# Scores staged in two groups of head pairs, a paced side network, and products on a tile of zeros as TensorE's first work

## The chip, the cores and the metric

The kernel runs on one Trainium2 chip, on 8 cores at once. Each core computes the first layer whole, for all 2048 tokens; the second layer's softmax attention and its experts are split, 256 tokens to a core. The metric is the device time of the slowest core in microseconds (us).

## The reference, cut to what matters

Two layers, each attention plus a feed-forward part on the same normalised input. The change lies in the first layer:

```python
x = L0_attn_x                       # (1, 2048, 128)
xn = layernorm(x)
qkv = xn @ Wqkv + bqkv              # 16 heads of 8
scores = einsum('bthd,bshd->bhts', q, k / sqrt(8)) + causal_mask
context = einsum('bhts,bshd->bthd', softmax(scores), v)
attn = context @ Wout + bout
h = bitlinear(xn, w_fc) + gate * (xn @ v.T @ fast_b.T @ u.T)   # 128 -> 512
ffn = bitlinear(relu(h) ** 2, w_proj)                          # 512 -> 128
x = x + attn + ffn
# the second layer: linear attention and softmax attention, then 8 experts, top 2
```

`bitlinear` rounds its weights to -1, 0, 1 times a scale.

## The kernel before, in words

**Front (`layer0_front`).** The tokens come in four chunks of 512. VectorE (DVE) takes statistics and normalises, TensorE (PE) transposes, and a projection gives q or k of one chunk. There are eight such units (`PROJECTED`): q of chunk 3, k of chunks 3, 0, 1, 2, and later q of 2, 1, 0. To keep precision each unit is split into three bf16 parts by ScalarE (ACT) and DVE. SyncE (SP) writes the parts to DRAM (`write_parts`, three DMAs) and loads them back as rows in score order (`stage_parts`, two DMAs, one for each half of the 128 partitions). The last three units are split while attention already runs (`split_late`, from the list `between`, by unit number).

**Attention (`attention`).** A job is one chunk of queries `cq` and one set `j` of four heads, which is two of the eight head pairs. There are 16 jobs, four for each chunk, chunk 3 first. A job needs its row maxima before its scores: "max" units (PE L799, with L809 for the mask), each reduced by DVE (L996). Thirty of them make job 0. Then come a transpose of the maxima ("turn", L815), a small DMA by SP, and the scores (L857), exponentials on ACT (L928) and products with the values (L879), four score instructions to a group. The maxima of the next job run beside the scores of this one. A finished job is moved by ACT (L949) and divided ("norm", L820, DVE L1025); four jobs of a chunk are transposed ("flip", L825) and projected ("proj", L842).

**Network.** The feed-forward part is 32 entries beside attention: for each chunk four "up" products (L890, ACT L938, squared on POOL L972) and four "down" products (L896, ACT L943, added to x on POOL L978). Its weights are transposed by the units "fc" (L829, L830) and "pr" (L834).

**Order.** All engines follow one list of events that `Plan.merge` makes when the program is written. It is a greedy planner: at each step it takes the kind of work whose modelled time has come. `arrives` holds the times at which it believes each chunk's q and k, and the weights of "fc" and "pr", to be there. The network is taken when no scores can run, or in long gaps.

Of the kernel before, what the change touches and what calls it, by code (L numbers as in the profile page):

```python
# [13 lines left out]
P = 128  # L14
# [7 lines left out]
CH = 512  # L22
# [66 lines left out]
def write_parts(sp, parts_dram, parts, runs, stored):  # L89

    place = 0
    for part, rising, count in runs:
        src = parts[:, part:part + count] if rising else parts[:, part:part + 1].to_broadcast([P, count, parts.shape[2]])
        sp.dma_start(parts_dram[:, place:place + count], src).then_inc(stored, 16)
        place += count


def stage_parts(sp, rows_of, parts_dram, chunk, staged):

    by_half = parts_dram.rearrange("(a b d) r t -> b (d r) a t", b=2, d=D)  # L100
    for half in range(2):
        sp.dma_start(rows_of(half, slice(64 * half, 64 * half + SCORE_ROWS), chunk), by_half[half]).then_inc(staged, 16)


def layer0_front(core, ps, c, x_chunks, first_weights, others, weights, qs, ks, rows_of, ones, wqkv, bias, bias_v, bout, w_fc,
# [19 lines left out]
    biask = core.sb("p0_biask", [P, 1])  # L125
    x_landed = [core.sem(f"l0_x_landed{n}") for n in range(NC)]
# [8 lines left out]
    stored = [core.sem(f"p0_stored{u}") for u in range(U)]  # L135
# [12 lines left out]
    def x_load(queue, place):  # L148
        queue.dma_start(*x_chunks[TOKENS[place]]).then_inc(x_landed[TOKENS[place]], 16)

    def sync(sp):
        x_load(sp, 0)
# [11 lines left out]
        def write(u):  # L164
            y, n = PROJECTED[u]
            sp.wait_ge(split, u + 1)
            write_parts(sp, parts_dram[y, :, :, columns_of(n)], parts[:, u], K_RUNS if y else Q_RUNS, stored[u])

        def stage(u):
            y, n = PROJECTED[u]  # L170
            sp.wait_ge(stored[u], STORED)
            stage_parts(sp, rows_of[y], parts_dram[y, :, :, columns_of(n)], n, (k_staged if y else q_staged)[n])

        for u in range(LATE):
            write(u)
            if u:
                stage(u - 1)
        stage(LATE - 1)
        for u in range(LATE, U):
            write(u)  # L180
            stage(u)
        sp.wait_ge(ones_placed, 32)

    def scalar(act):
        x_load(act, 1)
# [91 lines left out]
    def vector(dve):  # L277
        ch = Chain(dve, chain)

        def statistics(place):  # L280
            n = TOKENS[place]
            dve.wait_ge(x_landed[n], 16)
# [65 lines left out]
    def tensor(pe):  # L348
        pe.wait_ge(const_made, 3)
# [50 lines left out]
    return programs, tern_made, biased, late, [(sem, STORED) for sem in stored]  # L400
# [57 lines left out]
class Plan:  # L458
# [17 lines left out]
    def merge(self):  # L476
# [105 lines left out]
        while s < len(groups) * SB or m < len(groups) or first or special or others or network:  # L582
# [64 lines left out]
HALVES = 2  # L647

# [1239 lines left out]
```

## Time and profile before

| what | us |
|---|---|
| median of three runs (lowest to highest) | 688.76 (686.47 to 689.08) |
| the profiled execution | 687.06 |
| its span on the slowest core, core 6 | 685.2 |
| spans of the eight cores | 672.0 to 685.2 |
| PE, DVE, ACT, POOL busy on core 6 | 596.9, 506.6, 403.0, 122.3 |

The profile is of core 6. A matmul's end is modelled, so a PE that reads as busy may still have room. The granted clock is 1.0 at 2.4 GHz and 0.50 at 1.2 GHz.

### The profile page before, as it was taken

How to read it: one execution, taken by the hardware profiler on the slowest of the kernel's cores; microseconds unless marked ns; L12 is line 12 of the kernel's file. 1: busy time of each engine (PE TensorE's matmuls, PEld its weight loads, DVE VectorE, ACT ScalarE, POOL GpSimd, SP SyncE). 2: the span in 40 equal slices, each digit the busy share in tenths (PEclk: the TensorE clock that was granted, in tenths of full speed). 3: DMA queues.
4: the chain of work that ended last, by engine and by line, in shares of the span. 5: the costliest groups of instructions: out<-in, count | busy, mean ns of one | idle time of the engine just before them, and what ended most of it. 6: DMA issues, size and time to landing. Idle time of an engine off the chain costs nothing. (4 is left out here: it accounts for less than half of the span.)

```text
span 685.2 us, 12665 instructions; the slowest of 8 cores (672.0 to 685.2 us)
## 1 busy us (share of the span) xinstructions
PE 596.9 (87%) x4978; PEld 260.6 (38%) x4978; DVE 506.6 (74%) x780; ACT 403.0 (59%) x911; POOL 122.3 (18%) x167
## 2 busy tenths in 40 slices
PE   4679889999999999999999999989775249999698
PEld 1424432323222333232333344424644004456497
DVE  5778799899999988988888888551485267991254
ACT  3512158788877877888887787554135004665342
POOL 3764220101010011010011112243553000000000
PEclk9968799999999999999999999956998556999699
DMA  5995700000000000000000000000559950000000
GB/s 134 263 238 119 148 1 1 2 1 1 1 2 1 1 1 2 1 2 2 2 1 1 2 3 2 2 1 0 174 115 226 273 128 2 2 4 2 1 1 9
DMA packets 35540, 32.11 MB, mean 47 GB/s; under 512 B 7156, under 2 KB 33924, under 8 KB 35220
## 3 DMA queue, kind: packets, MB, share of 16 engines
q1 hardware_dynamic: 31560, 26.05, 15.8%
q10 hardware_dynamic: 3920, 5.24, 2.6%
q8 instruction: 40, 0.66, 0.4%
q14 instruction: 20, 0.16, 0.1%
HBM read 21.17 MB, written 9.96 MB: 45 GB/s over the span
## 5 line engine op out<-in xcount | busy, mean ns | idle before, releaser
L996 DVE TENSOR_REDUCE a_part_max<-psum 128x2 f32<-128x1024 f32 (+3 forms) x336 | 379.2, 1170 | 60.7 <-PE psum L809 36.6
L928 ACT ACTIVATE a_probs<-psum 128x512 f32<-128x512 f32 (+8 forms) x768 | 335.1, 521 | 137.2 <-PE psum L857 73.9
L879 PE MATMUL psum<-a_probs,values 128*9 128x512 f32 (+15 forms) x1792 | 180.9, 479 | 2.1 <-POOL a_probs L960 1.7
L857 PE MATMUL psum<-qs,ks 50*128 50x512 bf16 (+3 forms) x640 | 166.6, 362 | 6.4 <-ACT a_probs L928 3.8
L799 PE MATMUL psum<-ks,qs 48*128 48x512 bf16 (+3 forms) x640 | 135.8, 359 | 10.6 <-DVE a_part_max L996 6.4
L857 PEld LDWEIGHTS psum<-qs,ks 50*128 50x128 bf16 x640 | 45.8, 94 | 159.3 <-ACT a_probs L928 139.3
L960 POOL TENSOR_SCALAR_AFFINE_SELECT a_probs<-a_probs 128x512 f32<-128x512 f32 x64 | 40.8, 638 | 330.1 <-ACT a_probs L928 329.7
L799 PEld LDWEIGHTS psum<-ks,qs 48*128 48x128 bf16 x640 | 35.6, 94 | 52.7 <-DVE a_part_max L996 32.4
L879 PEld LDWEIGHTS psum<-a_probs,values 128*9 128x9 f32 x1792 | 27.4, 89 | 56.6 <-issue 40.5
L799 PE MATMUL psum<-ks,qs_own 48*128 48x512 bf16 x96 | 24.2, 472 | 27.8 <-issue 15.6
L809 PE MATMUL psum<-future,rows 64*128 64x128 bf16 (+2 forms) x384 | 36.2, 218 | 0.0
L1025 DVE RECIPROCAL a_rden<-psum 128x16 f32<-128x16 f32 (+1 forms) x20 | 4.9, 247 | 37.2 <-PE psum L820 37.1
L809 PEld LDWEIGHTS psum<-future,rows 64*128 64x128 bf16 x384 | 25.6, 96 | 8.3 <-issue 0.5
L938 ACT ACTIVATE hidden<-psum 128x512 f32<-128x512 f32 x16 | 9.6, 597 | 29.6 <-PE psum L890 29.6
L857 PE MATMUL psum<-qs_own,ks 50*128 50x256 bf16 (+15 forms) x256 | 25.7, 235 | 0.0
L820 PEld LDWEIGHTS psum<-ident,a_ctx_rows 128*128 128x128 f32 x144 | 19.7, 210 | 12.4 <-DVE a_part_max L996 8.0
L820 PE MATMUL psum<-ident,a_ctx_rows 128*128 128x36 f32 x144 | 21.7, 298 | 1.4 <-ACT a_ctx_rows L949 1.1
L890 PE MATMUL psum<-cols,fcT 128*128 128x512 f32 x32 | 22.6, 796 | 0.0
L943 ACT COPY a_down_out<-psum 128x128 f32<-128x128 f32 x16 | 4.2, 265 | 30.1 <-PE psum L896 30.1
L896 PE MATMUL psum<-projT,hidden 128*128 128x128 f32 x128 | 21.0, 319 | 1.0 <-DVE x L1049 0.8
L1622 ACT ACTIVATE moe_silu<-psum 128x256 f32<-128x256 f32 x24 | 9.0, 383 | 20.1 <-PE psum L1603 14.3
L1627 POOL TENSOR_SCALAR n_var<-n_var 128x2 f32<-128x2 f32 x1 | 0.2, 219 | 115.0 <-DVE n_var L1672 115.0
(206 smaller groups left out, 561.9 us busy)
## 6 DMA issues: line engine op xcount, KB each, us to landing
ks<-parts SPq DMA_DIRECT2D x16, 384.0 KB, 8.1
parts<-a_probs SPq DMA_DIRECT2D x8, 384.0 KB, 3.1
qs<-parts SPq DMA_DIRECT2D x8, 384.0 KB, 6.1
parts<-a_probs SPq DMA_DIRECT2D x8, 256.0 KB, 3.6
gates<-in_tables SPq DMA_DIRECT2D x1, 2048.0 KB, 9.7
parts<-parts SPq DMA_DIRECT2D x4, 384.0 KB, 5.5
gates<-in_wg ACTq DMA_DIRECT2D x1, 1536.0 KB, 12.5
ups<-in_wu ACTq DMA_DIRECT2D x1, 1536.0 KB, 18.5
```

Of the source, the lines that this page charges most:

```text
L799: ins = pe.matmul(ps[:, bank + half, m * w:(m + 1) * w], qs[rows(half, False), cq, 2 * j + pr, i * P:(i + 1) * P], ks[rows(half, False), 2 ...
L809: ins = pe.matmul(ps[:, bank + half, 0:len(prs) * w].rearrange("p (m w) -> p m w", w=w)[:, :, masked + after:], c["rows64"][these, part], ...
L820: ins = pe.matmul(ps[:, bank, i * HR:(i + 1) * HR], ctx_rows[:, n % 2, i * P:(i + 1) * P], heads_of_rows, start=True, stop=True)
L857: ins = pe.matmul(bank[:, m, skip:W], ks[rows(half, True), 2 * j + pr, t * P:(t + 1) * P], qs[rows(half, True), cq, 2 * j + pr, skip:W], s ...
L879: ins = pe.matmul(ps[32 * g:32 * g + D + 1, O0, skip:W], values[:, t, HQ * j + g, :], probs[:, k % RING, g % 2, g // 2, skip:W], start=(t ...
L890: ins = pe.matmul(ps[:, bank_of(b), :], fcT[:, what * P:(what + 1) * P], cols[:, n * CH:(n + 1) * CH], start=True, stop=True)
L896: ins = pe.matmul(ps[:, bank_of(b), 0:P], relu[:, g, what * P:(what + 1) * P], projT[:, g, :], start=(g == 0), stop=(g == G - 1))
L928: act.activation(probs[:, k % RING, half, prs[0]:prs[-1] + 1, skip:W], ps[:, bank_of(b), :].rearrange("p (h q) -> p h q", h=HB)[:, :, skip:W],
L938: act.activation(relu[:, g, :], ps[:, bank_of(e), :], ACT.Relu).then_inc(exped, 1)
L960: pool.affine_select(out=corner, in_=corner, compare_op=ALU.is_ge, fill=0.0, base=0, pattern=[[0, 2], [0, 2], [1, masked]], channel_multip ...
L996: dve.tensor_reduce(part_max[live, b, :, kc].rearrange("p (h m i) -> p h m i", h=2, m=2)[:, :, prs[0]:prs[-1] + 1, i], ps[live, bank:bank ...
L1622: act.activation(silu[:, u % G, :], ps[:, u % G, 0:OWN], ACT.Silu).then_inc(silued, 1)
```

## The change

- **Two groups of head pairs.** Every write and every staging of q and k is done in two DMAs' worth: first the head pairs of job 0 (`PAIRS[0]`, 32 partitions), then the other six (96 partitions). SP sends the first group of the next unit ahead of the second group of an earlier one. PE waits per job for the group it needs.
- **The planner.** `arrives` of k is earlier, of "fc" and "pr" later. A new rule takes a network entry behind a max unit as long as its share, times `PACE`, is behind the share of scores done.
- **First work.** DVE fills a tile with zeros. PE multiplies it 96 times in four groups of 26 partitions (10 rounds of 512 columns, 6 of 256, 8 of 128), then four times over 128 partitions, ahead of the first transpose.
- **The first tokens** come in two DMAs, from SP and from ACT.

```diff
+EVERY_PAIR = slice(0, H // 2)
-def write_parts(sp, parts_dram, parts, runs, stored):
+def write_parts(sp, parts_dram, parts, runs, stored, pairs=EVERY_PAIR):
-    place = 0
+    place, rows = 0, slice(2 * D * pairs.start, 2 * D * pairs.stop)
...
-        sp.dma_start(parts_dram[:, place:place + count], src).then_inc(stored, 16)
+        sp.dma_start(parts_dram[rows, place:place + count], src).then_inc(stored, 16)
...
-        sp.dma_start(rows_of(half, slice(64 * half, 64 * half + SCORE_ROWS), chunk), by_half[half]).then_inc(staged, 16)
+        sp.dma_start(rows_of(half, slice(64 * half, 64 * half + SCORE_ROWS), chunk, pairs), by_half[half][:, pairs]
+                     ).then_inc(staged, 16)
...
     def sync(sp):
-        x_load(sp, 0)
+        x_load(sp, 0, slice(0, TC // 2))
...
-        for u in range(LATE):
-            write(u)
-            if u:
-                stage(u - 1)
-        stage(LATE - 1)
+        write(0, 0)
+        write(1, 0)
+        stage(0, 0)
+        stage(1, 0)
+        for u in range(2, LATE):
+            write(u, 0)
+            write(u - 2, 1)
+            stage(u, 0)
+            stage(u - 2, 1)
+        for u in range(LATE - 2, LATE):
+            write(u, 1)
+            stage(u, 1)
...
     def scalar(act):
+        x_load(act, 0, slice(TC // 2, TC))
...
     def vector(dve):
+        dve.memset(idle[:].bitcast(F32), 0.0).then_inc(idle_set, 1)
...
     def tensor(pe):
+        pe.wait_ge(idle_set, 1)
+        for bank, columns, times in ((0, CH, 10), (4, 2 * P, 6), (0, P, 8)):
+            for _ in range(times):
+                for g in range(4):
+                    pe.matmul(ps[:, bank + g, 0:columns], idle[32 * g:32 * g + 26, 0:P], idle[32 * g:32 * g + 26, 0:columns],
+                              start=True, stop=True)
+        for _ in range(4):
+            ins = pe.matmul(ps[:, 4, :], idle[:, 0:P], idle[:], start=True, stop=True)
+        ins.then_inc(idled, 1)
+        pe.wait_ge(idled, 1)
         pe.wait_ge(const_made, 3)
...
+            elif "network" in now and before == "max" and (len(self.network) - len(network)) * PACE * len(groups) * SB < len(self.network) * s:
+                take = "network"
...
+PACE = 0.6
+PAIRS = (slice(0, 2), slice(2, H // 2))
...
-             {("q", 3): 0, ("k", 3): 3000, ("k", 0): 9000, ("k", 1): 15000, ("k", 2): 21000,
-              ("q", 2): 35000, ("q", 1): 45000, ("q", 0): 55000, "fc": 8000, "pr": 16000},
+             {("q", 3): 0, ("k", 3): 3000, ("k", 0): 6000, ("k", 1): 9000, ("k", 2): 13000,
+              ("q", 2): 35000, ("q", 1): 45000, ("q", 0): 55000, "fc": 16000, "pr": 24000},
...
-                    if cq not in q_here:
-                        pe.wait_ge(*q_staged[cq])
-                        q_here.add(cq)
-                    if kc not in k_here:
-                        pe.wait_ge(*k_staged[kc])
-                        k_here.add(kc)
+                    for here, staged in ((q_here, q_staged[j][cq]), (k_here, k_staged[j][kc])):
+                        if staged not in here:
+                            pe.wait_ge(*staged)
+                            here.append(staged)
```

Counted over the whole list of events: before, 21 of the 32 network entries stand ahead of the first score, 3 among the last scores and 8 behind the last one. With the change 15 stand ahead of the first "turn" and one between it and the first score, 16 lie between score 194 and score 374 of 640, and none later.

PE before, from the masked max units of job 0 on: "fc" (L829, L830) is behind six units, and an "up" (L890) follows each max unit (L799).

```order
L829 MATMUL psum<-ident,tern 128x128 x4
L830 MATMUL psum<-uT,m 128x512
L799 MATMUL psum<-ks,qs 128x512 x4
L890 MATMUL psum<-cols,fcT 128x512
L799 MATMUL psum<-ks,qs 128x512 x2
L890 MATMUL psum<-cols,fcT 128x512
```

The same place with the change; line numbers are 30 higher (L829 is the max unit, L859 and L860 "fc", L920 "up").

```order
L829 MATMUL psum<-ks,qs 128x512 x14
L859 MATMUL psum<-ident,tern 128x128 x4
L860 MATMUL psum<-uT,m 128x512
L829 MATMUL psum<-ks,qs 128x512 x4
L920 MATMUL psum<-cols,fcT 128x512
L829 MATMUL psum<-ks,qs 128x512 x2
L920 MATMUL psum<-cols,fcT 128x512
```

Seven max units moved ahead of "fc" and of the first "up".

PE before, at the end of the first layer: the last products (L879), "norm", "flip", "proj" with the last eight network entries (L890, L896) among and behind them.

```order
L890 MATMUL psum<-cols,fcT 128x512
L879 MATMUL psum<-a_probs,values 9x256 x4
L879 MATMUL psum<-a_probs,values 9x128 x4
L890 MATMUL psum<-cols,fcT 128x512
L820 MATMUL psum<-ident,a_ctx_rows 128x36 x4
L890 MATMUL psum<-cols,fcT 128x512
L825 MATMUL psum<-ident,a_ctx_tok 128x128 x4
L890 MATMUL psum<-cols,fcT 128x512
L842 MATMUL psum<-wo,a_ctx_cols 128x128 x4
L896 MATMUL psum<-projT,hidden 128x128 x16
```

The same place with the change.

```order
L909 MATMUL psum<-a_probs,values 9x256 x4
L909 MATMUL psum<-a_probs,values 9x128 x4
L850 MATMUL psum<-ident,a_ctx_rows 128x36 x4
L855 MATMUL psum<-ident,a_ctx_tok 128x128 x4
L872 MATMUL psum<-wo,a_ctx_cols 128x128 x4
```

The eight entries are gone from here; they stand among the scores, each behind a max unit, as in this stretch:

```order
L829 MATMUL psum<-ks,qs 128x512 x2
L920 MATMUL psum<-cols,fcT 128x512
L909 MATMUL psum<-a_probs,values 9x384 x4
L887 MATMUL psum<-qs,ks 128x512 x2
L829 MATMUL psum<-ks,qs 128x512 x2
```

An "up" (L920) now stands between a max unit and a product (L909) of the running job.

## Rows read from the trace of the kernel before

**Rows 1.** The page: its head.

```profile
span 685.2 us, 12665 instructions; the slowest of 8 cores (672.0 to 685.2 us)
```

**Rows 2.** Timeline of PE, first work: start, us, instruction, idle time before.

```profile
8.33 1.15 PE L354 MATMUL psum<-ident,xn 128*128 128x128 f32 x4 [8.33 <-DVE xn L294]
10.25 2.05 PE L362 MATMUL psum<-cols,wqkv 128*128 128x512 f32 x2 [0.77 <-ACT cols L204]
...
15.71 1.03 PE L362 MATMUL psum<-cols,wqkv 128*128 128x512 f32 x2
```

**Rows 3.** Timeline of PE while the maxima of job 0 are made.

```profile
38.51 0.61 PE L799 MATMUL psum<-ks,qs 48*128 48x512 bf16 x2 [0.30 <-DVE a_part_max L996]
...
41.65 2.07 PE L830 MATMUL psum<-uT,m 16*128 16x512 f32 x2
...
45.83 2.07 PE L890 MATMUL psum<-cols,fcT 128*128 128x512 f32 x2
...
48.38 2.08 PE L890 MATMUL psum<-cols,fcT 128*128 128x512 f32 x2
...
66.29 1.12 PE L890 MATMUL psum<-cols,fcT 128*128 128x512 f32 x2
...
67.67 1.13 PE L890 MATMUL psum<-cols,fcT 128*128 128x512 f32 x2
```

**Rows 4.** Timeline of DVE in the same stretch.

```profile
35.76 5.91 DVE L996 TENSOR_REDUCE a_part_max<-psum 128x4 f32<-128x512 f32 x6 [3.90 <-PE psum L809]
43.76 0.69 DVE L1034 COPY fcT<-psum 128x512 f32<-128x512 f32 x1 [2.08 <-PE psum L830]
...
58.61 0.68 DVE L271 TENSOR_TENSOR p_rest<-p_flat,a_probs 128x512 f32<-128x512 f32 x1
...
60.53 7.10 DVE L996 TENSOR_REDUCE a_part_max<-psum 128x2 f32<-128x1024 f32 x6
...
88.52 0.22 DVE L1004 TENSOR_REDUCE a_neg_max<-a_part_max 128x16 f32<-128x64 f32 x1
```

**Rows 5.** Groups, 35 to 93 us: busy, mean ns, idle before, releasers.

```profile
L996 DVE TENSOR_REDUCE a_part_max<-psum 128x2 f32<-128x1024 f32 (+3 forms) x33 | 37.3, 1164 | 11.5 <-PE psum L799 6.9 <-PE psum L809 4.4
```

**Rows 6.** Windows of core 6: length, PE, PEld, DVE, ACT, POOL busy, PEclk, DMA.

```profile
52.00:56.00 4.00, 4.00 (x12) 1.29 (x10) 1.74 (x3) 1.19 (x2) 1.26 (x3) 0.64 0.48 107
...
444.00:474.00 30.00, 27.21 (x149) 7.98 (x145) 9.91 (x48) 15.55 (x43) 11.21 (x18) 0.50 0.00 1
```

**Rows 7.** Timeline of SP, DMA issues.

```profile
48.18 1.58 SPq L94 DMA_DIRECT2D parts<-a_probs  x3
```

**Rows 8.** Timeline of PE among the scores.

```profile
280.90 0.39 PE L857 MATMUL psum<-qs,ks 50*128 50x512 bf16 x2
...
282.85 0.60 PE L857 MATMUL psum<-qs,ks 50*128 50x512 bf16 x3
...
284.73 1.05 PE L879 MATMUL psum<-a_probs,values 128*9 128x512 f32 x8
...
289.54 1.04 PE L879 MATMUL psum<-a_probs,values 128*9 128x512 f32 x8
```

**Rows 9.** Timeline of ACT, the network's two kinds.

```profile
47.94 0.60 ACT L938 ACTIVATE hidden<-psum 128x512 f32<-128x512 f32 x1 [12.77 <-PE psum L890]
...
58.33 0.27 ACT L943 COPY a_down_out<-psum 128x128 f32<-128x128 f32 x1 [2.43 <-PE psum L896]
```

**Rows 10.** Timeline of PE, late network entries.

```profile
426.49 1.16 PE L896 MATMUL psum<-projT,hidden 128*128 128x128 f32 x8
...
470.68 2.07 PE L890 MATMUL psum<-cols,fcT 128*128 128x512 f32 x2
...
480.46 3.81 PE L896 MATMUL psum<-projT,hidden 128*128 128x128 f32 x32 [0.75 <-DVE x L1049]
...
488.75 5.18 PE L1248 MATMUL psum<-x,pick 128*128 128x128 f32 x32
```

**Rows 11.** Timeline of DVE, its first work of layer 1.

```profile
485.63 0.87 DVE L1109 BATCH_NORM_STATS2 n_st<-x 128x6 f32<-128x128 f32 x4 [5.19 <-PEq L757]
```

More of the change, by code:

```diff
@@ L125, in layer0_front @@
     biask = core.sb("p0_biask", [P, 1])
+    idle, idle_set, idled = core.sb("p0_idle", [P, CH], mybir.dt.float32r), core.sem("p0_idle_set"), core.sem("p0_idled")
     x_landed = [core.sem(f"l0_x_landed{n}") for n in range(NC)]
@@ L134, in layer0_front @@
         core.sem(f"p0_{n}") for n in ("mm", "moved", "high", "rested", "middle", "v_ready", "v_moved", "kb", "split"))
-    stored = [core.sem(f"p0_stored{u}") for u in range(U)]
+    stored = [[core.sem(f"p0_stored{u}_{part}") for part in range(2)] for u in range(U)]
     w = [w_fc[:], w_proj[:].rearrange("p (g d) -> p g d", g=G)]
@@ L146, in tiles_of, with x_load @@
         return range(n * TC, (n + 1) * TC)
[L148 to L149 removed]
+    def x_load(queue, place, tiles=slice(0, TC)):
+        dst, src = x_chunks[TOKENS[place]]
+        queue.dma_start(dst[:, tiles], src[:, tiles]).then_inc(x_landed[TOKENS[place]], 16)
     def sync(sp):
[L152 removed]
+        x_load(sp, 0, slice(0, TC // 2))
         for dst, src in first_weights:
@@ L399, in layer0_front @@
     late = [split_late(u) for u in range(LATE, U)]
-    return programs, tern_made, biased, late, [(sem, STORED) for sem in stored]
+    return programs, tern_made, biased, late, [(sem, STORED) for both in stored for sem in both]
 SRING, RING = 3, 4
@@ L1709, in build, with full @@
         q_parts_dram = core.dram("q_parts", (P, PRODUCTS, OWN), BF16)
-        q_staged = [[core.sem(f"q{y}_staged{n}") for n in range(NC if y == 0 else 1)] for y in range(2)]
-        k_staged = [[core.sem(f"k{y}_staged{n}") for n in range(NC)] for y in range(2)]
+        q_staged, k_staged = ([[core.sem(f"{what}0_staged{n}_{part}") for part in range(2)] for n in range(NC)] for what in "qk")
+        q1_staged, k1_staged = [core.sem("q1_staged")], [core.sem(f"k1_staged{n}") for n in range(NC)]
         def rows_in(q):
-            return [lambda half, rows, n: q[rows, n], lambda half, rows, n: ks[rows, :, n * CH:(n + 1) * CH]]
-        def full(sems):
-            return [(sem, STAGED) for sem in sems]
+            return [lambda half, rows, n, pairs: q[rows, n, pairs],
+                    lambda half, rows, n, pairs: ks[rows, pairs, n * CH:(n + 1) * CH]]
+        def full(sems, j):
+            return [(sem[min(j, 1)] if j is not None else sem, STAGED) for sem in sems]
         def tokens(ap):
@@ L1763, in build @@
                       (lambda these, part, i, kc, w: c["future"][these, part], None),
-                      wo, x, x, full(q_staged[0]), full(k_staged[0]), probs, parts_stored, next_layer_loads, before=front, base_ready=(biased, 1),
+                      wo, x, x, [full(q_staged, j) for j in range(NQ)], [full(k_staged, j) for j in range(NQ)], probs, parts_stored, next_layer_loads, before=front, base_ready=(biased, 1),
                       network=(cols, fcT, projT, hidden, tern, m1, uT, gate, tern_made), aside=norms.early(),
```

31 lines of the change are left out of this document (17 added, 14 removed).

## The prediction

> **What bounds the kernel now.** I read the head of the page [rows 1], then the timelines of PE and DVE stage by stage. The chain of waits that ended last covers only the experts at the end, which the change leaves alone, so the stages have to be taken apart by hand.
>
> The front runs to about 35 us and starts slowly. The first projection took 2.05 us and an equal one 1.03 us five microseconds later [rows 2]: PE began at 1.2 GHz and had 2.4 by then. PE had done nothing before 8.33 us.
>
> From 35.76 to 88.52 us the maxima of job 0 are made, 52.76 us in all [rows 4]. DVE has thirty reductions to do here, the first six in 5.91 us and the rest at 7.10 / 6 = 1.18 us, three late splits of 1.92 us (58.61 to 60.53), and three copies of "fc" and "pr" of 0.69 us [rows 4]: 5.91 + 24 x 1.18 + 3 x 1.92 + 3 x 0.69 = 42.1 us. So DVE stands idle for about 10.7 of the 52.8 us. It waits for PE: the reductions alone show 11.5 us of idle time, 3.90 of it ahead of the first [rows 4, 5], and the copy of "fc" 2.08 more [rows 4]. PE makes DVE wait because an "up" follows each max unit and takes 2.07 us at first and 1.13 us later: the pair repeats every 48.38 - 45.83 = 2.55 us at 1.2 GHz and every 67.67 - 66.29 = 1.38 us at 2.4 [rows 3]. Between 52 and 56 us the granted clock is 0.64 in the mean [rows 6], half speed for 72% of these four microseconds, so it came back at about 55 us, nine after the first "up".
>
> Among the scores a pair of groups takes 289.54 - 284.73 = 4.81 us, 2.40 a group [rows 8]. Two reductions take DVE 2.36 us, so DVE sets this pace. Where PE catches up, a group with two max units takes it 282.85 - 280.90 = 1.95 us [rows 8]. PE thus has about 0.45 us to spare in a full group.
>
> At the end of the layer DVE is done with its part and idle for 5.19 us [rows 11], while PE does the last four "down" products, 3.81 us from 480.46 [rows 10].
>
> **The change part by part.** All sums are made against the profiled execution, 687.06 us with a span of 685.2, so 1.9 us lie around the span. That execution lies 1.7 us under the median of the runs, 688.76, and I add these at the end.
>
> *First work.* Up to 1.0 us is gained at the first projection (2.05 less 1.03). Against it stands the length of the new work. No row shows four groups of rows at once; the nearest is the pair of max products, on two halves of the rows, which takes 0.61 us together at the low clock for 512 columns [rows 3]. If four run side by side like these two, the added work is 10 x 512 + 6 x 256 + 8 x 128 + 4 x 512 = 9,728 columns, 19 times 512, so at most 19 x 0.61 = 11.6 us, and half of it at full clock. It can start at about 1.3 us, after the zeros, so it ends between 7 and 13 us, where the first transposes began at 8.33 [rows 2]. If the groups run one behind the other it is 64 times 512 columns, 20 to 39 us. I take side by side, as the halves do, and an end near 9.5 us: 1.0 lost, 1.0 won, sum **0**, bounds -1.5 and +4.
>
> The Trainium skill, "TensorE: Matmul & The Clock Gate", section "Part 3: Packing small matmuls — row/col tiling", says that matmuls in different row groups run concurrently and gives 3.07x for four. By that page my estimate of the new work would be some 30% longer than fully side by side.
>
> *Two groups.* The eight units make 40 more DMAs (five each, doubled). A write takes SP 1.58 / 3 = 0.53 us [rows 7], so SP issues for 21 us more. In the trace no max unit waits for a DMA: the waits of the reductions go back to PE's own products [rows 5]. So the earlier landing has nothing to win by itself. It allows the max units to run first, which the planner now believes. The cost is hidden as long as the first group of the last k chunk lands before its units begin. By the order of the queue 38 DMAs stand up to its end in place of 25, so 13 x 0.53 = 7 us more of issuing. Its units, the last eight of thirty, begin some 30 us after the first maxima. I cost it at **0**, bounds 0 and +3.
>
> The Trainium skill, "DMA: Bandwidth & Descriptors", section "Rules for kernel authors", speaks against this part: small transfers should be coalesced, and two transfers to disjoint halves of the partitions serialise. By that page the split would only cost issue time; the rows agree that it wins nothing unless the order of work changes.
>
> *Maxima of job 0.* Thirteen max units now run at DVE's pace before "fc". Six plus seven units and one split take 5.91 + 8.3 + 1.9 = 16.1 us. PE is lightly loaded here and I expect the low clock. "fc" then costs the same 2.1 us wait. Of the first "up" pairs two or three run at 2.55 us against DVE's 1.18, 3 to 4 us, of which the second split covers 1.9. As in the trace I expect the clock back nine microseconds after the dense work begins, which is after the third "up". The remaining pairs at 1.38 us cost 0.2 each, and the third split hides most. DVE's own waits come to about 2.1 + 1.4 + 0.2 = 3.7 us in place of 10.7: **-7**, bounds -10 (no waits) and +1 (all pairs at the low clock).
>
> *Network among the scores.* Sixteen entries of 1.13 us of PE (18 us), and on ACT 8 x 0.60 + 8 x 0.27 = 7.0 us [rows 3, 9], come into 45 groups of scores. Those groups have 45 x 0.45 = 20 us of PE to spare, which covers 18 in sum but not at every place: PE has only two slots of max units and three of scores ahead. The lower bound is 0, the upper 16 x 1.13 = 18. I take ACT's 7.0, as for an engine that also has little room: **+7**.
>
> *The late entries.* Three "down" products among the last scores take 3 x 1.16 = 3.5 us of PE [rows 10], when no reductions are left to hide them: **-3.5**. Behind the last score eight entries go. DVE's idle 5.19 us [rows 11] shrinks to the barrier, say 0.7: -4.5. The four "up" products there, up to 2.07 us each at the low clock [rows 10], could give 2 more. On core 6 the clock was at half from 444 to 474 us [rows 6] and these dense products ended that; without them layer 1 may begin at half clock, where L1248 alone would take about 5 us more than its 5.18 [rows 10]. I take **-4.5**, bounds -6.5 and +1.
>
> The sum: 0 + 0 - 7 + 7 - 3.5 - 4.5 = **-8**. 687.06 - 8 = 679.1, and with the 1.7 us to the median about **680.5 us**, 1.2% under 688.76.
>
> **The rivals.**
>
> *A. The clock stays low.* Every network pair of the maxima of job 0 runs at 2.55 us. Twelve pairs then cost 12 x 1.37 = 16 us of waiting, less the splits 4, and "fc" 2: 14 in place of 10.7, so +3.5 for this term. For it: the first thirteen units leave PE half idle. Against it: in the trace dense pairs did bring the clock back, with the same pairs. 687.06 + 3.5 + 7 - 8 + 1.7 = 691; if it returns halfway, 686. The Trainium skill, "TensorE: Matmul & The Clock Gate", section "Why this matters for your kernels", asks for TensorE to be kept busy and warns of idle gaps; by that rule the thin stretch speaks against this change.
>
> *B. The network is paid in full.* PE becomes the bound among the scores and the term is +18: 691.5, about the same as before or a little slower. For it: PE reads as busy nearly throughout. Against it: the 1.95 us of a group where PE catches up.
>
> *C. The first work overstays* (the slower side). The four groups run one behind the other and PE's first transposes wait. At 20 us for the new work they begin 13 us late, 12 net of the faster projection: 680.5 + 12 = 692.5; at 39 us, 711. It decides once the work is longer than about 15 us, where it eats the 8 us won. For it: no row shows four groups together. Against it: two halves do run together.
>
> *D. The network is hidden.* The groups' room takes it whole: 680.5 - 5 = 675, or 672 with the tail's extra.
>
> **How the numbers follow.** My forecast has 0.48, D 0.14, A 0.16, B 0.10, C 0.12. The predicted time is 680.5. The range leaves out the far end of C and the best of D: 671 to 692. A measurement can tell about 0.5%, here 3.4 us, from no change. Faster by more than that (under 685.3): the forecast and D nearly whole, with a small part of A: 0.61. Within 0.5% (to 692.2): most of A and B, and a little of the forecast: 0.25. Slower: C and the rest: 0.14.
>
> **What would show it.** The first transposes should start by about 9 us with the first projection at 1.03; a start behind 15 us shows C. From the first reduction to L1004's successor should be about 46 us and not 52.8; "up" pairs that repeat at 2.55 us to the end show A. Among the scores, the stretch that holds the sixteen entries should grow by about 7 us; 15 or more shows B, under 3 D. DVE's idle time before layer 1 should be near 1 us. I am wrong above all if the max units of job 0 wait for their staging, or if layer 1's start slows by what the tail gives.

## The result

The changed kernel takes 695.19 us (median of 7 runs, 689.46 to 696.82), the kernel before 687.93 beside it: a ratio of 1.010, with a 95% interval of 1.0057 to 1.0144. It is slower by 7 us, where the prediction had it faster by 8. The profiled execution took 692.31 us; its slowest core is core 5. Ratios and means here leave out the executions in which one die ran at a lower clock, as one of r1 with 729.01 us.

To see where the time went, each core's trace was cut at the starts of ACT's exponentials (L928 before, L958 now), of which there is one for each of the 640 scores; the first exponential of layer 1 ends the last stage but one. The table has the mean over the eight cores of one profiled execution each.

| stage | before, us | after, us | difference | predicted |
|---|---|---|---|---|
| start to score 0 | 92.6 | 91.4 | -1.2 | -7 |
| score 0 to 192 | 113.3 | 112.6 | -0.7 | 0 |
| score 192 to 384 (all 16 entries) | 112.4 | 127.5 | **+15.2** | +7 |
| score 384 to 576 | 105.0 | 106.4 | +1.4 | 0 |
| score 576 to 639 | 44.1 | 39.4 | -4.7 | -3.5 |
| to layer 1's first exponential | 95.0 | 89.6 | -5.4 | -4.5 |
| layer 1 | 115.2 | 115.3 | +0.1 | 0 |
| sum | 677.6 | 682.1 | +4.6 | -8 |

The execution of the kernel before that is cut here has 677.6 us in the mean over its cores, and its runs together have about 680. So the sums of such differences, here and below, come out some 2 us too high, and the ratios decide.

The end of the layer gave what was expected. Two stages did not: the first, and that of the sixteen entries.

### The profile page after: what moved, and what is told of

Read it like the earlier page. It is cut to its first block and busy times, and to the rows that moved or that the text cites. A ratio compares the mean times of both kernels' runs of the same rounds, so it can differ in the third digit from the quotient of the medians.

```text
span 690.6 us, 12918 instructions; the slowest of 8 cores (674.2 to 690.6 us)
## 1 busy us (share of the span) xinstructions
PE 602.3 (87%) x5078; PEld 263.4 (38%) x5078; DVE 507.5 (73%) x781; ACT 405.0 (59%) x911; POOL 122.0 (18%) x167
## 3 DMA queue, kind: packets, MB, share of 16 engines
q1 hardware_dynamic: 31944, 25.92, 15.5%
## 5 line engine op out<-in xcount | busy, mean ns | idle before, releaser
L958 ACT ACTIVATE a_probs<-psum 128x512 f32<-128x512 f32 (+8 forms) x768 | 337.3, 519 | 144.7 <-PE psum L887 79.8
L909 PE MATMUL psum<-a_probs,values 128*9 128x512 f32 (+15 forms) x1792 | 182.4, 483 | 1.6 <-ACT a_probs L958 1.2
L887 PE MATMUL psum<-qs,ks 50*128 50x512 bf16 (+3 forms) x640 | 161.2, 363 | 13.0 <-DMA qs<-a_max_rows 6.9
L829 PE MATMUL psum<-ks,qs 48*128 48x512 bf16 (+3 forms) x640 | 131.2, 361 | 13.8 <-DVE a_part_max L1026 9.6
L887 PEld LDWEIGHTS psum<-qs,ks 50*128 50x128 bf16 x640 | 43.9, 94 | 166.4 <-ACT a_probs L958 138.5
L829 PEld LDWEIGHTS psum<-ks,qs 48*128 48x128 bf16 x640 | 34.9, 95 | 55.5 <-DVE a_part_max L1026 35.1
L909 PEld LDWEIGHTS psum<-a_probs,values 128*9 128x9 f32 x1792 | 27.1, 89 | 56.3 <-issue 40.0
L829 PE MATMUL psum<-ks,qs_own 48*128 48x512 bf16 x96 | 24.2, 472 | 26.9 <-issue 14.9
L839 PE MATMUL psum<-future,rows 64*128 64x128 bf16 (+2 forms) x384 | 34.5, 220 | 0.0
L1002 POOL TENSOR_TENSOR hidden<-hidden 128x512 f32<-128x512 f32 x16 | 16.6, 1039 | 64.1 <-ACT hidden L968 64.1
L887 PE MATMUL psum<-qs_own,ks 50*128 50x160 bf16 (+15 forms) x256 | 25.9, 240 | 0.0
L829 PEld LDWEIGHTS psum<-ks,qs_own 48*128 48x128 bf16 x96 | 5.7, 98 | 37.7 <-issue 23.4
L920 PE MATMUL psum<-cols,fcT 128*128 128x512 f32 x32 | 19.9, 707 | 0.0
```

The source lines that it names most:

```text
L829: ins = pe.matmul(ps[:, bank + half, m * w:(m + 1) * w], qs[rows(half, False), cq, 2 * j + pr, i * P:(i + 1) * P], ks[rows(half, False), 2 ...
L839: ins = pe.matmul(ps[:, bank + half, 0:len(prs) * w].rearrange("p (m w) -> p m w", w=w)[:, :, masked + after:], c["rows64"][these, part], ...
L887: ins = pe.matmul(bank[:, m, skip:W], ks[rows(half, True), 2 * j + pr, t * P:(t + 1) * P], qs[rows(half, True), cq, 2 * j + pr, skip:W], s ...
L909: ins = pe.matmul(ps[32 * g:32 * g + D + 1, O0, skip:W], values[:, t, HQ * j + g, :], probs[:, k % RING, g % 2, g // 2, skip:W], start=(t ...
L920: ins = pe.matmul(ps[:, bank_of(b), :], fcT[:, what * P:(what + 1) * P], cols[:, n * CH:(n + 1) * CH], start=True, stop=True)
L958: act.activation(probs[:, k % RING, half, prs[0]:prs[-1] + 1, skip:W], ps[:, bank_of(b), :].rearrange("p (h q) -> p h q", h=HB)[:, :, skip:W],
```

## The profile after

PE's timeline of its first work, core 5 (start, us, instruction, idle time before); it answers [rows 2].

```profile
1.51 6.17 PE L371 MATMUL psum<-p_idle 26*128 26x512 f32 x96 [1.51 <-DVE p_idle L296]
7.61 1.19 PE L374 MATMUL psum<-p_idle 128*128 128x512 f32 x4
8.86 0.66 PE L382 MATMUL psum<-ident,xn 128*128 128x128 f32 x4
10.29 1.10 PE L390 MATMUL psum<-cols,wqkv 128*128 128x512 f32 x2 [0.77 <-ACT cols L221]
```

The zeros end at 8.8 us, and the first projection takes 1.10 in place of 2.05. The 96 products on 26 rows have 10 x 512 + 6 x 256 + 8 x 128 = 7,680 columns if four run side by side, 15 times 512. They took 6.17 / 15 = 0.41 us for 512, and the four products of a round start within 0.02 us of each other, so the groups do run together.

DVE's timeline of the maxima of job 0, against [rows 4].

```profile
35.85 8.18 DVE L1026 TENSOR_REDUCE a_part_max<-psum 128x4 f32<-128x512 f32 x8 [4.81 <-PE psum L839]
...
53.95 0.69 DVE L1064 COPY fcT<-psum 128x512 f32<-128x512 f32 x1 [2.07 <-PE psum L860]
...
80.89 0.22 DVE L1034 TENSOR_REDUCE a_neg_max<-a_part_max 128x16 f32<-128x64 f32 x1
...
82.62 0.21 DVE L1051 COPY a_max_rows<-psum 32x128 bf16<-32x128 bf16 x1 [0.49 <-PE psum L845]
```

From the first reduction to L1034 it is 80.89 - 35.85 = 45.0 us, where it was 52.8 [rows 4]. But core 6 had the longest of the eight stretches before (48.3 to 52.8 us, mean 50.0), and this core has one of the shortest now (45.0 to 47.4, mean 46.2). Over the cores 3.8 us are won here, not 7.8. PE's "up" products in between, against [rows 3]:

```profile
56.02 2.07 PE L920 MATMUL psum<-cols,fcT 128*128 128x512 f32 x2
...
58.57 2.08 PE L920 MATMUL psum<-cols,fcT 128*128 128x512 f32 x2
...
60.90 1.13 PE L920 MATMUL psum<-cols,fcT 128*128 128x512 f32 x2
```

The third one is back at full clock. The turned maxima are ready at 82.83, and now SP must send them.

SP's timeline around that moment (L98 writes parts, L106 stages them, L804 sends the turned maxima).

```profile
77.36 3.48 SPq L98 DMA_DIRECT2D parts<-a_probs  x6
82.97 2.71 SPq L106 DMA_DIRECT2D qs<-parts  x4
...
87.17 1.45 SPq L804 DMA_DIRECT2D qs<-a_max_rows  x2
```

PE's timeline, the first score.

```profile
92.68 1.03 PE L887 MATMUL psum<-qs,ks 50*128 50x512 bf16 x3 [6.93 <-DMA qs<-a_max_rows]
```

The same DMA and score before, core 6:

```profile
90.74 1.43 SPq L772 DMA_DIRECT2D qs<-a_max_rows  x2
93.35 0.60 PE L857 MATMUL psum<-qs,ks 50*128 50x512 bf16 x3 [0.40 <-DMA qs<-a_max_rows]
```

SP works through its program in order. The turn's DMA stands behind the staging of the last q unit and three loads of layer 1, and goes out 87.17 - 82.83 = 4.3 us after its data are there. From its issue to the first score it takes 92.68 - 87.17 = 5.5 us, where it took 93.35 - 90.74 = 2.6. PE is idle for 6.93 us, and of the 7.8 us between these two cores 0.7 are left. Over the eight cores the DMA goes out 2.0 us late (0.0 to 4.3) and takes 2.2 us more to the score: 4.2 us, a little more than the maxima gave.

Windows of core 6 before and core 5 after, from score 192 to score 384: length, busy time of PE, PEld, DVE, ACT, POOL, then the granted clock, the DMA share and GB/s.

```profile
206.78:320.18 113.40, 110.58 (x871) 34.34 (x870) 100.73 (x110) 92.67 (x195) 7.64 (x12) 0.97 0.01 1
```

```profile
205.40:332.95 127.55, 125.56 (x1021) 43.52 (x1017) 111.89 (x120) 101.14 (x213) 20.01 (x29) 1.00 0.01 2
```

Before, PE was busy for 110.58 of 113.40 us: 2.8 us of room in the whole stretch. Now it is 125.56 of 127.55. The entries' own products in that stretch, from the groups of core 5 (busy, mean ns of one):

```profile
L926 PE MATMUL psum<-projT,hidden 128*128 128x128 f32 x64 | 9.3, 288 | 0.0
L920 PE MATMUL psum<-cols,fcT 128*128 128x512 f32 x16 | 9.0, 644 | 0.0
```

That is 18.3 us for 16 entries, 1.14 each. DVE's busy time grew too, by 11.2 us: the planner put nine more max units into this stretch (93 in place of 84).

DVE's first work of layer 1, against [rows 11]:

```profile
490.76 0.87 DVE L1139 BATCH_NORM_STATS2 n_st<-x 128x6 f32<-128x128 f32 x4 [0.54 <-PEq L789]
```

DVE's idle time ahead of layer 1 fell from 5.19 us to 0.54. PE's last work of the first layer ("norm", "flip", "proj") and its first long work of layer 1, core 5:

```profile
482.82 1.90 PE L850 MATMUL psum<-ident,a_ctx_rows 128*128 128x36 f32 x8 [0.79 <-ACT a_ctx_rows L979]
485.49 1.09 PE L855 MATMUL psum<-ident,a_ctx_tok 128*128 128x128 f32 x4 [0.77 <-DVE a_ctx_tok L1057]
487.45 2.04 PE L872 MATMUL psum<-wo,a_ctx_cols 128*128 128x128 f32 x8 [0.88 <-DVE a_ctx_cols L1062]
...
493.88 5.46 PE L1278 MATMUL psum<-x,pick 128*128 128x128 f32 x32
```

The first three before, core 6:

```profile
475.33 0.98 PE L820 MATMUL psum<-ident,a_ctx_rows 128*128 128x36 f32 x8
...
477.08 0.62 PE L825 MATMUL psum<-ident,a_ctx_tok 128*128 128x128 f32 x4
...
478.58 1.13 PE L842 MATMUL psum<-wo,a_ctx_cols 128*128 128x128 f32 x8
```

Without the "up" products among them the three take 5.0 us in place of 2.7: the granted clock is 0.50 from 480 to 490 us, where it was 0.92. The long product takes 5.46 us against 5.18 [rows 10], so the low clock falls on the tail and hardly on layer 1.

## The experiments

Twelve kernels ran. Ratios are to the kernel before, run beside each. The stage columns are differences to the kernel before in us, cut as in the table above.

| kernel | ratio (95%) | to score 0 | 0 to 192 | 192 to 384 | 576 to 639 | to layer 1 |
|---|---|---|---|---|---|---|
| changed kernel | 1.010 (1.006 to 1.014) | -1.2 | -0.7 | +15.2 | -4.7 | -5.4 |
| r1 turn first | 0.998 (0.995 to 1.002) | -4.4 | -1.2 | +15.1 | -6.3 | -3.5 |
| r5 late units whole | 0.997 (0.995 to 0.999) | -5.6 | -1.2 | +15.4 | -5.8 | -3.8 |
| r4 planner of before | 1.002 (1.000 to 1.005) | +1.0 | +1.5 | -0.6 | +0.9 | +0.9 |
| r3 no zeros | 1.010 (1.007 to 1.013) | +0.2 | -0.4 | +15.1 | -5.7 | -3.6 |
| r2 late entries at 194 | 1.007 (1.003 to 1.010) | +1.2 | +0.2 | +11.0 | +1.4 | -3.5 |
| r8 late entries at 20 | 1.013 (1.010 to 1.016) | +1.2 | +11.6 | +0.1 | +2.4 | -3.2 |
| r12 old maxima | 1.012 (1.009 to 1.016) | -4.7 | 0.0 | +16.6 | +2.1 | -3.0 |
| r6 entries at the tail | 1.020 (1.015 to 1.024) | -1.7 | +3.1 | +14.8 | -4.2 | +0.5 |
| r7 entries in the last jobs | 1.014 (1.010 to 1.017) | +0.6 | +3.7 | +14.6 | -1.1 | -3.4 |
| r9 zeros, old planner | 0.997 (0.993 to 1.002) | -3.5 | +0.8 | -0.4 | +0.7 | -1.1 |
| r10 zeros, new planner | 1.001 (0.996 to 1.005) | -4.5 | -1.5 | +15.4 | -3.8 | -3.3 |
| r13 zeros in the last jobs | 1.008 (1.004 to 1.012) | -5.5 | -0.9 | +15.5 | -0.6 | -5.5 |

The start of score 0 varies from one execution to the next: r2, r8 and the kernel before have the same order up to there and differ by 1.2 us, r6 and r7 by 2.3. From score 0 to 576 kernels of the same order agree within 1.6 us in each stage.

### SP's queue: r1 and r5

r1 moves the staging of the last q unit and layer 1's loads behind the first turn's DMA.

```diff
-            for part in range(2):
-                stage(u, part)
+            if u < U - 1:
+                for part in range(2):
+                    stage(u, part)
...
                     sp.dma_start(qs[...], max_rows[...]).then_inc(max_loaded[n % 2], 16)
+                    if last and n == 0:
+                        last(sp)
+                        more_loads(sp)
```

> The changed kernel, but SP sends the first turn's DMA ahead of the staging of the last q unit and of the loads of layer 1 (PE, DVE and ACT are left as they are). Theory 'SP's queue': in the changed kernel DVE had the maxima of job 0 turned at 82.6 us, while SP sent the turn's DMA only at 87.17, and PE stood idle for 6.93 us and fell to half clock. With the turn first the first score product starts at about 86 to 87 us in place of 92.7, the half clock of 88 to 98 us goes, and the total falls by 5 to 7 us, to about the time of the kernel before (ratio 0.995 to 1.003). Rival 'the landing': the turn's DMA still has to pass the transfers that are under way, or the products wait next for the first groups; the first score then stays at 91 us or later and the total changes by less than 2 us.

r5 moves the staging of all three late q units there, and writes and stages each whole.

```diff
         for u in range(LATE, U):
-            for part in range(2):
-                write(u, part)
-            for part in range(2):
-                stage(u, part)
+            write_parts(sp, parts_dram[...], parts[:, u], Q_RUNS, stored[u][0])
+        def stage_late(queue):
+            for u in range(LATE, U):
+                stage_parts(queue, rows_of[y], parts_dram[...], n, q_staged[n][0])
```

> The changed kernel with SP relieved further: the three late q units are written in one group, and all their staging stands behind the first turn's DMA. The order of PE, DVE and ACT is that of the changed kernel. Theory 'SP's queue': with the staging of the last unit alone moved, the turn's DMA still went out 1.2 us after its data were there, behind three more writes; now it goes out at once, the first score comes at 85 to 86.5 us (mean of the cores) in place of 88.2 there and 91.4 in the changed kernel, and the time is 1 to 3 us under that kernel's (ratio to before 0.994 to 0.998). Scores 192 to 384 still take 14 to 16 us more than before. Rival: the landing of the data, or the products on PE ahead of the scores, set the first score at 88 anyway: no change.

DVE, SP and PE of r5 on core 0: the copy of the turned maxima, its DMA, the first score.

```profile
82.99 0.21 DVE L1062 COPY a_max_rows<-psum 32x128 bf16<-32x128 bf16 x1 [0.49 <-PE psum L856]
```

```profile
83.30 1.45 SPq L812 DMA_DIRECT2D qs<-a_max_rows  x2
84.80 2.97 SPq L106 DMA_DIRECT2D qs<-parts  x6
```

```profile
85.95 0.59 PE L898 MATMUL psum<-qs,ks 50*128 50x512 bf16 x3
```

Now the DMA goes out 0.1 us after the copy, and PE comes to the first score without a wait. Score 0 is 3.2 us earlier than in the changed kernel with r1, 4.4 with r5 (87.0 us in the mean, half a microsecond later than its theory had it), and the ratio falls from 1.010 to 0.998 and 0.997. The theory of SP's queue holds. Over the cores of r5 the DMA goes out 0.1 us after the copy and takes 2.65 us to the score, so both the late issue and the long way to the score are gone. The ratio's fall, 1.2% or 8 us, is more than the 3.2 us of r1's stage; the mean over the cores fell by 4.9 (683.7 to 678.8). Where the rest lies stays open. r5's interval ends just under 1, and overlaps r1's.

The Trainium skill, "DMA: Bandwidth & Descriptors", section "Rules for kernel authors", asks for small transfers to be coalesced. r5 does so (three writes and two loads for each late unit again, in place of six and four), but it moves their staging too, so its 1.2 us over r1 at score 0 don't show what the coalescing alone is worth.

### The groups and the zeros: r4 and r3

r4 is the changed kernel with the planner of before (`arrives` as before, no rule with `PACE`).

```diff
-            elif "network" in now and before == "max" and (...) * PACE * ... :
-                take = "network"
...
-("k", 0): 6000, ("k", 1): 9000, ("k", 2): 13000, ... "fc": 16000, "pr": 24000
+("k", 0): 9000, ("k", 1): 15000, ("k", 2): 21000, ... "fc": 8000, "pr": 16000
```

> The changed kernel with the planner of before (its times of arrival, no rule on the network behind max units): two groups, first work and the halved first load alone. Theory: order and pace among the scores are those of before, so scores 192 to 384 take the same as before within 1 us; the maxima of job 0 take 52 to 53 us, and the turn's DMA now finds SP later than before, so the first score comes 0 to 4 us later than before's 93.35; total +0 to +4 us on the kernel before (ratio 1.000 to 1.006). Rival 'the groups cost by themselves': transfers of two groups slow the scores too, total +7 or more, which would explain the whole of the changed kernel's loss; or the earlier groups are worth something by themselves, total under the kernel before by 2 or more.

Without the new order the groups, the zeros and the halved load cost 0.2% (0 to 0.5). Scores 192 to 384 take what they took before. So the loss comes from the order of work and from what the groups do to it at SP.

r3 leaves out PE's products on zeros, which touch no output.

```diff
-        for bank, columns, times in ((0, CH, 10), (4, 2 * P, 6), (0, P, 8)):
-            ...
-            ins = pe.matmul(ps[:, 4, :], idle[:, 0:P], idle[:], start=True, stop=True)
```

> The changed kernel without PE's products on zeros (DVE still fills the tile). By the prediction's step 'first work' (sum 0): the first projection takes 2.05 us again in place of 1.10, the first transposes start at 8.3 to 8.9 us, the first reduction of job 0 within 1 us of 35.85, and the total within 1 us of the changed kernel. Rival: the early clock is worth something later on (the clock stays up in the front): first reduction 2 us or more later and the total 2 us or more longer.

PE's timeline of r3, core 4:

```profile
10.65 1.15 PE L373 MATMUL psum<-ident,xn 128*128 128x128 f32 x4 [10.65 <-POOL n_rstd L253]
12.57 2.05 PE L381 MATMUL psum<-cols,wqkv 128*128 128x512 f32 x2 [0.77 <-ACT cols L221]
```

The first projection takes 2.05 us again. The ratio is that of the changed kernel, and the 1.4 us at score 0 lie within the spread of that stage. The zeros show no worth in the time of the slowest core. In the mean over the cores a small one isn't excluded: the first reduction of job 0 starts at 36.8 us in r3 and at 35.6 in the changed kernel, and the runs lie at 686.7 and 683.7 us.

### The price of an entry: r2, r8 and r12

r2 is the kernel before; only its 11 late entries move, behind max units from score 194 on. r8 has them from score 20 on.

```diff
+def spread_late(plan, first, step): ...   # late entries, one behind a max unit each `step` scores
+spread_late(EVERY, 194, 17)               # r8: spread_late(EVERY, 20, 15)
```

> The kernel before; of its order only one thing is changed: the 11 network entries of the end of the layer stand behind max units between scores 194 and 364, one each 17 scores. The order of the max units, of the scores and of all else is left. Theory 'max units': in the changed kernel scores 192 to 384 took 15 us longer mainly because the planner, to place each entry, brought max units there from later, and DVE sets the pace; without that the stretch grows by 3 to 5 us, the end of the layer gives 9 to 10 back, and the total is 5 us under the kernel before (ratio about 0.993). Rival 'the entries are paid': PE has no room there, each of the 11 entries costs its 0.9 us or more, the stretch grows by 10 or more and the total stays within 1 us of the kernel before.

> The kernel before with its 11 late network entries behind max units among scores 20 to 172, one each 15 scores; the rest of its order is left. With scores 194 to 364 each cost 1.1 us. Theory 'PE's whole time': PE is as good as full there too (39.3 to 39.5 of 40 us), so each costs 0.9 us or more, 10 us in all, and the total is that of the kernel with the entries at 194 to 364 (ratio 1.004 to 1.008). Rival 'DVE sets the pace in the first jobs' (37.5 to 38 of 40 us busy), as the prediction had it for all scores: each costs under 0.5 us, and the total is at or under the kernel before.

Windows of r2 (core 2), score 192 to 384:

```profile
206.91:331.39 124.48, 120.67 (x935) 42.23 (x934) 101.71 (x110) 97.51 (x206) 14.99 (x23) 0.99 0.01 1
```

Windows from score 20 to 172, the kernel before (core 6) and r8 (core 7):

```profile
105.34:194.09 88.75, 87.36 (x666) 24.38 (x667) 84.60 (x84) 74.06 (x155) 5.13 (x8) 1.00 0.01 1
```

```profile
105.48:205.60 100.12, 97.88 (x730) 31.49 (x730) 85.72 (x84) 78.99 (x167) 12.06 (x19) 1.00 0.01 1
```

With the same max units, eleven entries cost 11.0 us in r2 and 11.6 in r8, 1.0 to 1.05 each. So r2's theory "max units" misses (3 to 5 us were expected), and of r8's two the first has the price right, with a total over its range (1.013 for 1.004 to 1.008). The place makes no difference: PE is busy for 97.5% of the first stretch before and for 98.4% of the second. DVE has 95% in the second, which looked like the bound and wasn't. Eight of the entries had cost only 3.2 to 3.5 us in all behind the last score, 0.4 each: so much the last stage but one gives back. The three "down" products taken from score 579 gave nothing back: that stage grew. So r2 ends 4.5 us over the kernel before by its ratio, where its rival had the two equal.

r12 asks whether the planner's other order of the max units is to blame. It takes everything behind the first score in the order of the kernel before, and keeps the 16 entries at their scores; the rest is r5.

```diff
+def behind_first_score(plan, old): ...    # units, scores and products from `old`, entries from `plan`
+behind_first_score(EVERY, BEFORE)
```

> The changed kernel's order with the late q units whole behind the first turn's DMA, but from the first score on the units, scores and products stand in the order of the kernel before; the 16 network entries stay at their scores (within two). Theory 'the entries are paid in PE': the stretch of scores 192 to 384 grows by 16 to 18 us over the kernel before with this order too (1.0 to 1.1 each, as the 11 entries cost there), so the planner's other order of the max units is not what cost; scores 576 to 592 no longer give 4 us back, and the total is 3 to 6 us over the kernel with the planner's order (1.002 to 1.006 of before). Theory 'the order of the max units': the stretch grows by 8 us or less, and the total is 4 us or more under that kernel.

Windows of r12 (core 2), score 192 to 384:

```profile
202.57:331.55 128.98, 124.86 (x951) 43.40 (x950) 101.63 (x110) 100.17 (x212) 19.60 (x28) 1.00 0.01 1
```

DVE's busy time is back at 101.63, and the stretch still grew by 16.6 us. In this order the entries alone make it longer, by 1.04 us each. The planner's order is even the better one: it leaves no max units for the last jobs, where the order of before has four; these jobs take 38.2 us with it in r5 and 46.2 here. That, not the moved "down" products, is where the -4.7 of that stage comes from. The ratio, 1.012, is worse than expected.

### Other places: r6 and r7

From r5, r6 puts the entries elsewhere: 2 ahead of the first score with two more max units, 6 among scores 171 to 196, 8 behind the last. r7 puts the last eight among scores 587 to 629.

```diff
+place_network(EVERY, 12, [("max", n) for n in (27, 28, 29, 30, 32, 35)] +
+              [("scores", n) for n in (171, 176, 181, 186, 191, 196)] +
+              [("end", n) for n in (0, 2, 3, 4)])     # r7: [("scores", n) for n in range(587, 635, 6)]
```

> As the kernel with the late q units whole, and the 16 network entries among the scores put elsewhere: 2 ahead of the first score (with two max units more there), 6 among scores 171 to 196, where DVE is nearer to full than PE, 8 behind the last score as in the kernel before. Theory 'PE is the bound among the scores and an entry costs 1.1 us there': scores 192 to 384 take no more than 2 us longer than in the kernel before, the six cost 3 to 6 us, the end of the layer takes 4 to 5 us more again than in the changed kernel; total 5 to 8 us under the kernel with the late q units whole, about 0.985 to 0.990 of the kernel before. Theory 'the planner's order of the max units is what costs': the stretch stays 8 us or more longer than before and the total no better than that kernel's.

> As the one before it, with the eight entries of the end put among scores 587 to 629, where no maxima are left to make. Theory: PE has gaps there (8.5 to 8.9 us busy of 10), so an entry costs less than the 0.5 us that it costs behind the last score, and the gaps filled keep the clock up: 1 to 4 us under that kernel. Rival: PE and ACT hand each other the work there, each entry costs its 1.1 us, or more at half clock: 3 us or more over it.

The first theory for r6 missed. What the second forecast came about: without fifteen of the sixteen entries the stretch is still 14.8 us longer than before, and the total is over r5's. Windows of r6 (core 3), score 192 to 384, where only one entry is left:

```profile
208.94:337.21 128.27, 118.92 (x949) 37.65 (x945) 110.80 (x120) 94.99 (x198) 8.27 (x14) 0.93 0.01 1
```

PE is busy for 6.6 us less than after the change, and the stretch is no shorter. PE now stands idle for 9.4 us of it, and the clock is 0.93 in the mean: 17.1 us at half speed on this core and four others, which take 128.2 to 128.3 us, and 10.2 us on the other three, which take 125.3 to 125.6. That is 2.7 us for 6.9 at half speed. At this rate, as an estimate, the low clock costs 4 to 7 us, and about 9 remain for the nine more max units (DVE is busy for 110.80 us against 100.73) and the one entry. So in the planner's order the stretch is long without the entries too, and in the order of before the entries alone make it long (r2, r12). How the changed kernel's 15.2 us divide between entries and max units stays open. The Trainium skill, "TensorE: Matmul & The Clock Gate", section "Why this matters for your kernels", warns of idle gaps between matmuls. The row agrees in so far as the low clock comes with the 9.4 us of idle time; which gaps brought it down stays open.

r7 keeps the clock up in the last jobs (0.96 on core 2, against 0.70 in r6 on core 3), but they take 3.1 us longer than in r6, which eats most of the 3.9 saved behind the last score. By the ratios r7 is 4 us under r6, as its theory had it, but the two intervals overlap and the two stages show 0.8 us, so the gain isn't shown.

### Zeros against the low clock: r9, r10 and r13

These use the change's own means, products on zeros, where the clock is low later. All stand on r5; r9 with the planner of before.

```diff
+        fill(pe, 3, 5)                                # ahead of the wait for v_moved 3
         pe.wait_ge(v_moved, 3)
...
+                if u < 6 and ...:                     # r10: u < 13
+                    before["tensor"].fill(pe, S0 + 1, 2)
```

> The planner of before (21 entries ahead of the first score, none among scores 0 to 579), with the two groups, the first work on zeros and the late q units whole behind the first turn's DMA; new are products on zeros where PE waits at the end of the front (5 and 4 of 512 columns) and behind the first six max units (2 each). Theory 'half clock in the maxima of job 0': in the kernel before the clock is at half from about 37 to 54 us, and 'fc' and five 'up' products make DVE wait there. If the zeros hold the clock, the up pairs repeat at 1.38 us from the first on, the first score comes at 85 to 88 us in place of 92.6, scores after it as before, and the total is 4 to 7 us under the kernel before (ratio 0.990 to 0.995). Rival 1: the zeros don't hold the clock, and each of the twelve delays a max unit by 0.4 us at half clock: first score 93 to 98, total up to 5 us over. Rival 2: the clock is held but the staging of k is next: first score 90 to 92.

> The changed kernel's order with the late q units whole behind the first turn's DMA, and products on zeros at the end of the front (5 and 4) and behind the first thirteen max units (2 each). There the clock was at half from about 37 to 61 us; 'fc' and the first two 'up' products ran in it. If it is held, 'fc' takes 1.7 us in place of 3.2 and the two ups 1.1 each: first score 2 to 4 us ahead of that kernel's 87.0, total 1 to 4 us under it (0.992 to 0.996 of before). Rival: the zeros delay the max units: first score at 87 or later, total over it.

Windows of r9 (core 6), while the first maxima are made:

```profile
36.00:40.00 4.00, 4.00 (x33) 2.00 (x32) 3.89 (x5) 0.00 (x0) 3.77 (x4) 1.00 0.85 173
40.00:44.00 4.00, 2.75 (x13) 1.17 (x13) 3.11 (x5) 0.00 (x0) 3.92 (x2) 1.00 0.73 214
44.00:48.00 4.00, 4.00 (x8) 0.86 (x8) 3.93 (x6) 0.60 (x2) 2.04 (x2) 0.57 0.88 181
```

The kernel before had a clock of 0.72, 0.50 and 0.50 in these windows. With the zeros the clock holds to 44 us and falls behind a wait of 1.25 us for DVE's two steps for "fc". Over the cores the maxima take 47.7 us in place of 50.0. Score 0 comes 3.5 us early, between the theory's 5 to 8 and its second rival's 1 to 3, and at 0.9974 with an interval that holds 1 it is no shown gain. In r10 its rival holds: score 0 is 1.1 us later than in r5, and the ratio is over r5's.

r13 adds one product on zeros behind each product of the last jobs.

```diff
                     product(n)
+                    if fill and at is not None:
+                        fill(pe, at, 1)
```

> The changed kernel's order with the late q units whole behind the first turn's DMA, and one product on zeros of 512 columns behind each product of the last jobs, from score 582 or so on, where no maxima are left; there cores run 10 to 28 us at half clock, and those that run longest at it are the slowest. If the zeros hold the clock: time at half clock in scores 576 to 639 under 8 us in the mean (16 without), these scores take 35 to 37 us in place of 38.2, the slowest cores gain most, total 1 to 4 us under that kernel (0.991 to 0.996 of before). Rival: each costs its 0.2 to 0.4 us on PE, 3 to 5 us in all, and the clock falls all the same: total over it.

Windows of r13 (core 1), the last jobs:

```profile
435.30:482.30 47.00, 42.85 (x252) 16.59 (x255) 15.36 (x76) 25.43 (x67) 13.37 (x22) 0.70 0.00 1
```

The clock is 0.70, where r5's slowest core had 0.67: the zeros didn't hold it, and these scores take 5 us longer than in r5. The rival holds.

## Why the prediction was wrong

It missed in its sign. Two of its steps failed, and a third was sized on the wrong row.

*Two groups, cost 0.* **Failed.** The step asked only whether the first group of the last k chunk lands in time. No row shows a max unit waiting for it. But SP also sends the turn's DMA, in the same program and behind the late q units, which the change doubled to ten DMAs each. On core 5 the maxima were turned 7.9 us earlier than on core 6 before, and their DMA went out only 3.6 us earlier and took 2.9 us more to the first score. Over the cores the step cost 4.2 us, and r5 gets 4.4 back.

*Maxima of job 0, -7.* The time after the change is right: 45.0 us on core 5 and 46.2 over the cores, against 46 forecast, with the clock back after the second "up" instead of the third on core 5. The time before was read on core 6, which had the longest of the eight, 52.8 us where the mean is 50.0. So the step is worth -3.8 and not -7 over the cores, and it reached the first score as -1.2. With SP out of the way (r5) that is -5.6: 4.1 from the maxima and most of the rest from the front. But five entries fewer stand ahead of the first score there, and they had to be paid later.

*Network among the scores, +7.* **Failed**, by 8 us. The step took 0.45 us of room in a full group from one pair of groups and multiplied it by 45, 20 us. The window of the stretch has 2.8 us of room in all. With the change PE is busy for 125.56 of 127.55 us there, at a clock of 1.00, so PE is the bound, as rival B had it, and the stretch grew by 15.2. r2, r8 and r12 show 1.0 to 1.05 us for an entry in the order of before. That the 15.2 are the entries' alone isn't shown, as r6 keeps 14.8 without fifteen of them. DVE's 2.36 us of reductions in the 2.40 of one group were taken for the bound of the whole stretch; in its mean, PE is busy for 97.5% and DVE for 89%.

*The late entries, -3.5 and -4.5.* The sum is right (-4.7 and -5.4), one reason is not. Eight entries behind the last score were worth 3.0 to 5.5 us in the kernels without them there, and DVE's wait fell to 0.54, as said. The low clock that the step feared for layer 1 lies in the tail, where it takes 2.3 us of the gain on the two profiled cores. The -4.7 of the last jobs came from the planner's earlier max units; the "down" products taken from there were worth nothing (r2). That the two agree there is luck.

*First work, 0.* Right within about 1 us: the zeros end at 8.8 us against 9.5 forecast, the projection takes 1.10, the ratio doesn't change (r3). Rival C is false, and so is A, the low clock: only the first two "up" products took 2.07 us. D is false too; a network hidden whole would have made its sum 680.5 - 7 = 673.5, not 675.

As a sum: -7 became -1.2 (+6), +7 became +15.2 (+8), and the rest is within 2 us.

## What to carry to other kernels

Read the room of an engine from the window of the whole stretch that will take the work, not from one group in which it happens to catch up: an engine at 97% has no place for 18 us, and an entry there costs nearly its full duration wherever it is put (1.0 to 1.05 us of 1.14). Size a step on the mean of the cores: the slowest core may be slow through the very row that is read. When a stage is made shorter, follow its last result through every queue that carries it: an engine that issues its DMAs in program order holds a short urgent transfer behind long ones that could wait. Work moved from an idle tail (0.4 us an entry) into a full stretch (1.0) loses, however evenly it is spread.

## What was not expected of the hardware

Taking fifteen entries out of a dense stretch hardly made it shorter (14.8 us over before in place of 15.4 in r5): the granted clock fell from 1.00 to 0.93 there, which by the estimate above costs 4 to 7 us (r6). Products on zeros held the clock at 1.00 ahead of "fc" (r9) but not among the last jobs, where each core's time at half clock was 10 to 28 us with them (r13), much as in r5.
